# Feed-forward convolution: one of the six chunks on TensorE goes to GpSimd

### Which function is being tuned?

```python
def bit_linear(x, w):
    xq = x + jax.lax.stop_gradient(act_quant(x) - x)
    wq = w + jax.lax.stop_gradient(weight_quant(w) - w)
    return jnp.einsum('bsd,hd->bsh', xq, wq)
...
h = bit_linear(x, w1)                                       # 256 -> 1024
h = depthwise_conv1d(h.transpose(0, 2, 1), conv_w, conv_b)  # 3 taps, padding 1
h = h.transpose(0, 2, 1)
h = jax.nn.silu(h)
return bit_linear(h, w2)                                    # 1024 -> 256
```

### Which lines change?

Chunk 5 goes from TensorE to VectorE and chunk 3 from VectorE to GpSimd: TensorE has five chunks (before six), VectorE two as before, GpSimd one. ScalarE makes the middle tap of GpSimd's chunk too. GpSimd multiplies the two outer taps into buffers of their own and adds them to the middle tap, four operations on 128x272. ScalarE activates the chunks in the order 0, 1, 2, 4, 3, 5, 6, 7. GpSimd's loop makes the diagonal one turn later, ahead of the taps of the next group, and the residual's addition after them. On VectorE the taps come one `dequant` later. Waits follow the new order. (New semaphores `ff_p1` and `ff_p2` are declared; that hunk is left out.)

```diff
--- before.py
+++ after.py
@@ -81,8 +81,10 @@
 
 JP = FJ // 2
 NPAIR = GROUPS * JP
-PE_CHUNKS = (0, 2, 4, 5, 6, 7)
-DVE_CHUNKS = (1, 3)
+PE_CHUNKS = (0, 2, 4, 6, 7)
+DVE_CHUNKS = (1, 5)
+POOL_CHUNK = 3
+SILU_ORDER = (0, 1, 2, 4, 3, 5, 6, 7)
 UP_BANKS = (0, 6)
 CONV_BANKS = (2, 3)
 SCALE_BANK = 4
@@ -236,6 +238,9 @@
         sv = [r.take([FJ, GN]) for _ in range(2)]
         si = r.take([FJ, GN], BF16)
         tt = {j: r.take([GB, S]) for j in DVE_CHUNKS}
+        head = Region(moe_w, HEAD_SLOT * WE, HEAD_SLOT * WE + C * FF)
+        tt[POOL_CHUNK] = head.take([GB, S])
+        tap = [head.take([GB, S]) for _ in range(2)]
         mt = r.take([2, GN])
         am = [r.take([GN]) for _ in range(2)]
         mrs = r.take([GN])
@@ -655,11 +660,25 @@
                 at = slice(g * GN, (g + 1) * GN)
                 gp.tensor_tensor(hT[:, :, at], hT[:, :, at], fo[g % 2], ALU.add).then_inc(ff_res, 1)
 
-            for g in range(GROUPS + 1):
+            def pool_taps(g):
+                j = POOL_CHUNK
+                gp.wait_ge(ff_u, JP * g + j // 2 + 1)
+                for k in range(2):
+                    wait(gp, ff_p2, 4 * g - 1 + k)
+                    gp.tensor_scalar(tap[k], uu[j // 2][:, j % 2, :, 2 * k:2 * k + S],
+                                     convw[:, 3 * j + 2 * k:3 * j + 2 * k + 1], None, ALU.mult).then_inc(ff_p2, 1)
+                gp.wait_ge(ff_p1, g + 1)
+                for k in range(2):
+                    gp.wait_ge(ff_p2, 4 * g + 2 + k)
+                    gp.tensor_tensor(tt[j], tt[j], tap[k], ALU.add).then_inc(ff_p2, 1)
+
+            for g in range(GROUPS + 2):
+                if 0 < g <= GROUPS:
+                    scale_diagonal(g - 1)
                 if g < GROUPS:
-                    scale_diagonal(g)
-                if g > 0:
-                    ff_add(g - 1)
+                    pool_taps(g)
+                if g > 1:
+                    ff_add(g - 2)
 
             ln_rstd_all(2)
 
@@ -842,9 +861,9 @@
 
             def tap_mid(g, j):
                 act.wait_ge(ff_u, JP * g + j // 2 + 1)
-                wait(act, ff_s, (g - 1) * FJ + j + 1)
+                wait(act, ff_s, (g - 1) * FJ + SILU_ORDER.index(j) + 1)
                 act.activation(tt[j], uu[j // 2][:, j % 2, :, 1:S + 1], ACT.Identity, bias=convb[:, j:j + 1],
-                               scale=convw[:, 3 * j + 1:3 * j + 2]).then_inc(ff_t1, 1)
+                               scale=convw[:, 3 * j + 1:3 * j + 2]).then_inc(ff_p1 if j == POOL_CHUNK else ff_t1, 1)
 
             def silu(g, j):
                 if j == 0:
@@ -855,12 +874,15 @@
                     src = ps[:, CONV_BANKS[(on_pe(g, j) - 1) % 2], 0:GN]
                     act.activation(dst[:, j], src, ACT.Silu, bias=convb[:, j:j + 1]).then_inc(ff_s, 1)
                 else:
-                    act.wait_ge(ff_t2, 2 * on_dve(g, j))
+                    if j == POOL_CHUNK:
+                        act.wait_ge(ff_p2, 4 * g + 4)
+                    else:
+                        act.wait_ge(ff_t2, 2 * on_dve(g, j))
                     act.activation(dst[:, j].rearrange("p (b s) -> p b s", b=GB), tt[j],
                                    ACT.Silu).then_inc(ff_s, 1)
 
             def magnitude(g, k):
-                act.wait_ge(ff_s, g * FJ + 2 * k + 2)
+                act.wait_ge(ff_s, g * FJ + SILU_ORDER.index(2 * k + 1) + 1)
                 wait(act, ff_mx, 4 * g + 1 if k > 1 else 4 * g - 2 + k)
                 act.activation(av[k % 2], sv[g % 2][:, 2 * k:2 * k + 2], ACT.Abs).then_inc(ff_av, 1)
 
@@ -877,8 +899,10 @@
                 if g > 1:
                     out_scale(g - 2)
                 tap_mid(g, 3)
-                for j in range(1, FJ):
+                for j in SILU_ORDER[1:]:
                     silu(g, j)
+                    if j == 2:
+                        tap_mid(g, 5)
                     if j % 2 == 1:
                         magnitude(g, j // 2)
             out_scale(GROUPS - 2)
@@ -1198,6 +1222,8 @@
                 if g > 0:
                     wait(dve, ff_cv, on_pe(g - 1, 2 * p + 1))
                     wait(dve, ff_t2, 2 * on_dve(g - 1, 2 * p + 1))
+                    if p == POOL_CHUNK // 2:
+                        dve.wait_ge(ff_p2, 4 * g - 2)
                 b = UP_BANKS[n % 2]
                 dve.tensor_tensor(uu[p][:, :, :, 1:S + 1],
                                   ps[:, b:b + 2, 0:GN].rearrange("p j (b s) -> p j b s", b=GB),
@@ -1274,11 +1300,11 @@
                 dequant(JP * g + 2)
                 if g > 0:
                     token_scales(g - 1)
-                taps(g, 3)
                 if g > 1:
                     ff_out_half(g - 2, 0)
 
                 dequant(JP * g + 3)
+                taps(g, 5)
                 larger(g, 1)
                 if g > 1:
                     ff_out_half(g - 2, 1)
@@ -1643,7 +1669,7 @@
                 pe.wait_ge(ff_u, JP * g + j // 2 + 1)
                 if n > 1:
                     before = PE_CHUNKS[(n - 2) % len(PE_CHUNKS)]
-                    wait(pe, ff_s, (n - 2) // len(PE_CHUNKS) * FJ + before + 1)
+                    wait(pe, ff_s, (n - 2) // len(PE_CHUNKS) * FJ + SILU_ORDER.index(before) + 1)
                 for k in range(3):
                     ins = pe.matmul(ps[:, CONV_BANKS[n % 2], 0:GN], diag[:, PE_CHUNKS.index(j), k],
                                     uu[j // 2][:, j % 2, :, k:k + S], start=(k == 0), stop=(k == 2))
```

More of the change, by code:

```diff
@@ L343, in program @@
                  "at_mx at_sub at_p at_pTps at_pT at_ctxps at_rz at_ctx at_res at_ones").split()]
-        (ff_pad, ff_diag, ff_cv, ff_mm, ff_u, ff_t1, ff_t2, ff_s, ff_av, ff_mx, ff_tps, ff_scale, ff_dgs, ff_ips, ff_sps, ff_mr, ff_mul, ff_si, ff_ops, ff_fo, ff_res) = [sem(n) for n in (
+        (ff_pad, ff_diag, ff_cv, ff_mm, ff_u, ff_t1, ff_t2, ff_s, ff_av, ff_mx, ff_tps, ff_scale, ff_dgs, ff_ips, ff_sps, ff_mr, ff_mul, ff_si, ff_ops, ff_fo, ff_res, ff_p1, ff_p2) = [sem(n) for n in (
              "ff_pad ff_diag ff_cv ff_mm ff_u ff_t1 ff_t2 ff_s ff_av ff_mx ff_tps ff_scale "
-             "ff_dgs ff_ips ff_sps ff_mr ff_mul ff_si ff_ops ff_fo ff_res").split()]
+             "ff_dgs ff_ips ff_sps ff_mr ff_mul ff_si ff_ops ff_fo ff_res ff_p1 ff_p2").split()]
         (a1_y, a1_qps, a1_kps, a1_q, a1_k, a1_vps, a1_v, a1_wps, a1_w, a1_ops, a1_o, a1_pps, a1_res) = [
```

### Where does the old version spend its time?

One profiled execution on the slowest core, in us unless ns is written; L12 is line 12 of the kernel. 1 busy time (PEld: TensorE's weight loads), 2 busy tenths in 40 slices (PEclk: granted clock), 3 DMA queues, 4 the chain that ended last, 5 costly groups with the idle time before them and its releaser, 6 DMA issues.

```text
span 768.4 us, 11473 instructions
## 1 busy us (share of the span) xinstructions
PE 624.6 (81%) x3952; PEld 498.4 (65%) x3952; DVE 391.9 (51%) x926; ACT 253.2 (33%) x565; POOL 145.6 (19%) x192
## 2 busy tenths in 40 slices
PE   3986698988889846988997679988309999999992
PEld 2753366666667634766775446658209999999991
DVE  5354666777787545877787652243302222222224
ACT  0055255545554434644454232134002121121120
POOL 2020131322232262011211200001350000000065
PEclk9975699999998876999999767765558999999997
DMA  9600233323232043000000034000254554554534
GB/s 346 212 0 5 43 61 61 60 54 57 54 58 46 11 198 144 2 1 0 1 1 1 0 142 187 0 0 1 76 218 144 197 187 160 199 183 167 199 112 157
DMA packets 55334, 71.95 MB, mean 94 GB/s; under 512 B 39900, under 2 KB 47742, under 8 KB 50016
## 3 DMA queue, kind: packets, MB, share of 16 engines
q1 hardware_dynamic: 53000, 65.22, 26.7%
q0 software_dynamic: 1920, 5.51, 2.2%
q10 hardware_dynamic: 360, 0.52, 0.2%
HBM read 52.54 MB, written 18.70 MB: 93 GB/s over the span
## 4 chain that ended last, share of the span: by engine, by line
PE 58%; DVE 17%; issue 9%; POOL 8%; ACT 3%; DMA 3%; DVEq 0%; SPq 0%; POOLq 0%; ACTq 0%
PE ps L1840 10%; PE ps L1851 9%; PE ps L1564 4%; PE ps L1648 4%; DVE tm L1123 4%; PE ps L1462 3%; PE ps L1556 3%; PE ps L1524 2%; POOL hT L699 2%; POOL sorted_rows L686 2%; PE ps L1585 2%; PE ps L1802 2%; PE ps L1720 2%; PE ps L1487 2%; PE ps L1727 2%
## 5 line engine op out<-in xcount | busy, mean ns | idle before, releaser
L1840 PEld LDWEIGHTS ps<-yT,moe_w 128*128 128x128 f32 x768 | 91.3, 195 | 2.8 <-issue 1.7
L1840 PE MATMUL ps<-yT,moe_w 128*128 128x128 f32 x768 | 91.7, 279 | 1.1 <-ACT yT L933 1.1
L1851 PE MATMUL ps<-moe_w,yT 128*128 x384 | 86.7, 379 | 0.0
L1851 PEld LDWEIGHTS ps<-moe_w,yT 128*128 128x128 f32 x384 | 71.2, 190 | 8.7
L1648 PE MATMUL ps<-tm,moe_w 128*128 128x272 f32 x288 | 75.3, 409 | 0.0
L1419 DVE TENSOR_SCALAR yT<-ps,yT 128x128 f32<-128x128 f32 x96 | 27.0, 343 | 88.1 <-PE ps L1840 88.1
L933 ACT ACTIVATE yT<-ps 128x256 f32<-128x256 f32 x24 | 9.2, 384 | 166.9 <-PE ps L1829 166.9
L1648 PEld LDWEIGHTS ps<-tm,moe_w 128*128 128x128 f32 x288 | 55.8, 199 | 12.2 <-DVE tm L1202 0.5
L612 POOL TENSOR_TENSOR moe_w<-moe_w 68x544 f32<-68x544 f32 x32 | 38.6, 1206 | 116.4 <-DVE moe_w L1107 116.4
L699 POOL DMA_INDIRECT hT<-sorted_out,posu x17 | 16.1, 949 | 164.9 <-DMA sorted_out<-yT 160.0
L1428 DVE TENSOR_TENSOR yT<-ps,wi 128x256 f32<-128x256 f32 x24 | 10.2, 425 | 63.9 <-PE ps L1851 63.9
(11 more groups left out here) (217 smaller groups left out, 1162.6 us busy)
## 6 DMA issues: line engine op xcount, KB each, us to landing
moe_w<-in_moe_w SPq DMA_DIRECT2D x32, 1024.0 KB, 4.6
shift<-moe_w SPq DMA_DIRECT2D x32, 146.6 KB
moe_w<-shift SPq DMA_DIRECT2D x32, 144.5 KB
moe_w<-in_patches SPq DMA_DIRECT2D x4, 864.0 KB, 12.2
sorted_rows<-moe_w SPq DMA_DIRECT2D x3, 1024.0 KB, 8.1
sorted_out<-moe_w SPq DMA_DIRECT2D x3, 1024.0 KB, 9.6
yT<-sorted_rows SPq DMA_DIRECT2D x24, 128.0 KB, 2.2
sorted_out<-yT SPq DMA_DIRECT2D x24, 128.0 KB, 1.7
```

The lines of the kernel that those rows point to most:

```text
L1840: ins = pe.matmul(ps[:, 2 * (i % 2) + j // 4, j % 4 * P:(j % 4 + 1) * P], w1[i % W1_BUFS][:, c * FF + j * P:c * FF + (j + 1) * P], xT[i % ...
L1851: ins = pe.matmul(ps[:, 4 + i % 2, 0:D], hid[i % 2][:, j], moe_w[:, bass.ds(e * WE + C * FF + j * D, D)], start=(j == 0), stop=(j == FJ - 1))
```

### What were the times without the change?

| what | value |
| --- | --- |
| time, median of 3 runs | 766.21 us (761.65 to 769.03) |
| time of the profiled execution | 770.15 us |
| its span | 768.4 us |
| busy over the span: PE, DVE, ACT, POOL | 624.6, 391.9, 253.2, 145.6 us |
| 65 us of the feed-forward (335 to 400 us): convolution matmuls (L1648), 153 records | 39.7 us, 405 ns each |
| the same stretch: Silu of TensorE's chunks (L856) waited for them | 26.3 us |
| from one `down` to the next on the chain that ended last | 16.99, 16.99, 15.30, 15.30, 15.30 us |
| granted TensorE clock, 330 to 360 us and 360 to 420 us | 0.89 and 1.00 |

### Faster or slower?

Slower: a run takes 2.2% more time than it did.

The changed kernel takes 782.95 us (median of 4 runs, 777.84 to 783.91), the kernel before 765.64 us: a ratio of 1.0215, with a 95% interval of 1.0148 to 1.0281. It is slower by more than was forecast, and lies above the range.

The account below looks back on a forecast made before the run. A ring through GpSimd, ScalarE and VectorE was to bound the feed-forward: 1.19 + 3.5 + 1.2 + 10.8 = 16.7 us a group. Five groups pay 7 us, two gain some 0.5 each: +6, about 772 us, range 763 to 780.

Parts of the forecast that it names:

- the ring of engines: Steady feed-forward group: a ring through three engines, with GpSimd's operations now in it, 16.7 us, 1.4 more than before.
- the queue of GpSimd: On GpSimd, two multiplications and two additions stand behind the 1.19 us diagonal; chunk 3's activation follows only then.
- four operations of 3.5: GpSimd's two multiplications (1.05 us each) and two additions (about 0.7 each) of 272 columns, 3.5 us in all.
- an activation and magnitudes of 1.2: On ScalarE after GpSimd's operations: activation of chunk 3 (0.43 us) and magnitudes of chunks 2 and 3 (0.66), entered as 1.2.
- 10.8 us of VectorE: From VectorE's first maximum to the next diagonal: 12.63 us before, less the 1.84 idle, giving 10.8.
- VectorE's wait for TensorE: VectorE's 1.84 us idle before a dequantisation goes, as one convolution chunk less saves TensorE about 1.5 us.
- The slow groups: The two groups that took 17.0 us at a lower clock gain some 0.5 us each, as TensorE no longer ends their waits.
- Five groups at full clock: Five feed-forward groups at full clock each pay the longer ring's 1.4 us, 7 us together.
- The other side, 757 us: GpSimd's four operations finish under 2 us, the ring avoids GpSimd, seven groups save about 1.4 us; faster by over 1%: 0.11.

### Why was the prediction wrong?

The forecast was slower, by 6 us, and 772 us with a range of 763 to 780; measured were 782.95 us, 2.15% above the kernel before. The direction held, and so did the ring of engines that it named; the size did not, as a term was left out, and one of two causes of the delay was not seen. A group is below what lies between two of GpSimd's scale diagonals, and the feed-forward goes from its first matmul to the start of its last residual addition.

**The main cause.** The change puts the activation of chunk 3 behind two things at once: on GpSimd the four operations stand behind the diagonal, on ScalarE chunk 3 stands behind chunk 4. VectorE's first maximum then waits 3.12 us in a group (4.06 in the first), and the ring of VectorE, GpSimd and ScalarE sets the pace. With GpSimd's four operations put ahead of its diagonal, ScalarE's activations in their natural order, and all the moved work left on the engines that the change gives it to, the kernel took 749.8 us, 33 less, and the feed-forward 124.6 us for 154.7. One of the two alone left the wait at 3.04 us (the operations ahead of the diagonal, 776.4 us) and at 3.12 us (the natural order, 776.2 us). So it isn't the move to GpSimd that costs, but where the moved work stands. The forecast had the queue of GpSimd and did not see ScalarE's order, which holds chunk 3 at nearly the same time: chunk 4's activation ended at 370.17 us, GpSimd's last addition at 370.39.

**The ring, 16.7 us a group.** The chain from one diagonal to the next, through GpSimd, ScalarE and VectorE, was said to be a diagonal of 1.19 us, four operations of 3.5, an activation and magnitudes of 1.2, and 10.8 us of VectorE. The trace shows 0.78, 3.69 (366.70 to 370.39) and 1.18, and 11.68 us from the maximum to the next diagonal. The first three were near: 5.62 us in place of 5.9. The fourth was the missed one. In the changed kernel with six more matmuls a group, which keep TensorE busy ahead of the broadcast of the scale, it took 10.58 us (363.39 to 373.97), and the ring 16.17. The ring by itself therefore costs 0.87 us over the 15.30 of a steady group before.

**The step that failed: the clock was left out.** The forecast let VectorE's wait for TensorE simply go away and put nothing for what TensorE's own idle time does. In fact TensorE has less to do in a longer ring, and idles 3.04 us ahead of the broadcast of the scale. In the group read here (365.95 to 383.25 us) the granted clock then fell to 0.50 for 3.3 us; the broadcast and chunk 0 took 1.27 and 2.67 us for 0.62 and 1.54; the up product, the second product and the transposes behind them came late, and VectorE waited 0.27 + 0.64 us for them. With the six added matmuls, whose results nobody reads, in the idle time the clock stayed at 1.00 and the feed-forward took 10.3 us less, of the 15.8 the change had cost. The 5.5 left is near the forecast's 6, but by luck: between the diagonals it is 3.34 us in the first group, 0.83 and 0.82 gained in the two that took 16.99 us before, 0.86 to 0.90 in each of three steady ones, and 1.50 in the last, where the forecast had five times 1.4 less twice 0.5. The share of 10.3 is of this kernel: the one before had its own slow stretches (two intervals of 16.99 us), and with the added matmuls the clock is 1.00 from 300 to 410 us.

**The slow groups, said to gain 0.5 us each.** They lost: 17.36 us each for 16.99; with the clock kept by the added matmuls they took 16.16 and 16.17, a gain of 0.8. The kernel before has a mean clock of 1.00 from 360 to 420 us; the changed one is below 1.00 in every window of 15 us from 300 to 435, and in one interval the lower clock lasted so long that 15.30 became 18.86.

**Five groups at full clock.** The sum took the ring as 1.4 us longer in five groups and did not look at the first interval, in which one half of a second product runs and not two. Before it was 12.91 us, as less was to be done; the ring holds it like any other: 18.15 us, or 16.25 with the clock kept. That one interval costs 5.24 us of the 15.04 that the seven lose.

**The other side, 757 us.** This was the forecast's case for a faster kernel, and was said to need the four operations done in under 2 us. They took 3.7 us. Faster operations alone would not have done it: with the four put ahead of the diagonal they were done at 362.81 us, 4.5 us before chunk 4's activation began, and the maximum waited 3.04 us all the same. The other side is real, at 749.8 us, by two orders together in which nothing waits for the operations. The interval was then 13.85 us, 1.45 under 15.30. That this is near the 1.5 us of the convolution chunk that left TensorE shows no cause: VectorE is busy for 13.35 of 13.80 us there.

### What carries over to other kernels?

When work goes to an idle engine, ask where in that engine's queue it stands and what stands between it and its reader; two orders that each look harmless can hold the same operation at nearly the same time, so undo them together as well as alone. A wait that leaves TensorE idle can cost more than its length where the next work is on the path: look for matmuls that take twice as long behind an idle stretch, and count them as a term of their own. And work out a ring's pace for the first turns too, where there is less to do and the ring binds all the more.

### What did the runs show of the hardware?

The length of the idle time alone doesn't tell whether the clock falls. With GpSimd's four operations ahead of its diagonal, and nothing else altered in the changed kernel, TensorE idled 2.68 us and the broadcast behind took 1.27 us (338.23 us into the trace; clock 0.57 from 337 to 342); after 2.67 us of idle in a later group it took 0.72 (373.62), and the clock was 1.00. With only the activations in natural order it fell after 2.22 us to a mean of 0.59 over 3.6 us, in the changed kernel after 3.04 us to 0.57 over 4. There the same 3.04 us stood ahead of broadcasts of 0.72 to 1.27 us. What decides it was not tried.

Some operations of GpSimd and VectorE take longer beside each other. The diagonal takes 1.19 us in the kernel before and 0.78 in the changed one, where the operation of VectorE beside it reads TensorE's bank (L1285) and no longer a tap's two buffers. In the fastest kernel, with GpSimd's operations ahead of the diagonal and the activations in natural order, VectorE's operation on four columns (L1260) starts at 374.51 us, while GpSimd's additions run, and takes 0.70 us, against 0.17 in the changed kernel, where none runs; it ends at 375.21, the additions at 375.19. By the Trainium skill, SBUF — State Buffer, section SBUF: two separate sides, GpSimd and those operations of VectorE that run in a two-port mode or have two inputs in SBUF share a pair of ports as an exclusive lock, and the one that comes second is blocked. The two ends agree with that; whether this operation runs in such a mode no run here shows. The fastest kernel pays this in six of seven groups, so it is not what made the change slow.

In the changed kernel a multiplication by a column of scalars took GpSimd 1.01 us for 272 columns, an addition of two tensors 0.76 us.
